# Transposes placed singly inside two matrix products, and a sign product moved behind the next item's product 1

## The diff under test

In bodies 5 to 16 TensorE's order is new; the other bodies keep the old one, apart from product 3. The four transposes of h for the next item stand inside product 1: two of them ahead of its second quarter of three matmuls, one ahead of the third, one ahead of the fourth. Those of h2 stand in the same way inside product 2, in place of one group ahead of it (or in its middle). Product 3 no longer ends body i with tile i-5: it follows product 1 of body i with tile i-6. The programs of the other engines are unchanged.

```diff
--- before.py
+++ after.py
@@ -739,6 +739,29 @@
                 for _ in range(times):
                     t.matmul(ps_prep[1][:], ct_hi[:, 0:P], ct_hi[:, 0:D], start=True, stop=True)
 
+            def transpose_block(ps, src, b, s_done):
+                ins = t.transpose(ps[:, b * P:(b + 1) * P], src[:, b * P:(b + 1) * P], ident[:])
+                if b == KD - 1:
+                    ins.then_inc(s_done, 1)
+
+            def transpose1_in_product1(j, k):
+                if k == 1:
+                    at_least(pe, s_h, j + 1)
+                    at_least(pe, s_hT_lo, j)
+                    transpose_block(ps_hT, h, 0, s_hT_ps)
+                    transpose_block(ps_hT, h, 1, s_hT_ps)
+                elif k > 1:
+                    transpose_block(ps_hT, h, k, s_hT_ps)
+
+            def transpose2_in_product2(j, k):
+                if k == 1:
+                    at_least(pe, s_h2, j + 1)
+                    at_least(pe, s_h2T_lo, j)
+                    transpose_block(ps_h2T, h2, 0, s_h2T_ps)
+                    transpose_block(ps_h2T, h2, 1, s_h2T_ps)
+                elif k > 1:
+                    transpose_block(ps_h2T, h2, k, s_h2T_ps)
+
             def transpose1(j):
                 at_least(pe, s_h, j + 1)
                 at_least(pe, s_hT_lo, j)
@@ -749,9 +772,11 @@
                 at_least(pe, s_h2T_lo, j)
                 transpose(ps_h2T, lambda b: h2[:, b * P:(b + 1) * P]).then_inc(s_h2T_ps, 1)
 
-            def product(ps, hi, lo, expert, blocks=range(KD)):
+            def product(ps, hi, lo, expert, blocks=range(KD), between=None):
 
                 for k in blocks:
+                    if between is not None:
+                        between(k)
                     blk = slice(k * P, (k + 1) * P)
                     c_hi = ct_hi[:, bass.ds(expert * (KD * D) + k * D, D)]
                     c_lo = ct_lo[:, bass.ds(expert * (KD * D) + k * D, D)]
@@ -760,13 +785,13 @@
                     last = t.matmul(ps[:], lo[:, blk], c_hi, start=False, stop=(k == KD - 1))
                 return last
 
-            def product1(i, expert):
+            def product1(i, expert, between=None):
                 at_least(pe, s_hT_lo, i + 1)
                 at_least(pe, s_gu, i)
                 if fixed(i) and i < E:
 
                     pe.wait_ge(s_prep_lo, prep_no[i, KD - 1] + 1)
-                product(ps_z, hT_hi, hT_lo, expert).then_inc(s_z, 1)
+                product(ps_z, hT_hi, hT_lo, expert, between=between).then_inc(s_z, 1)
 
             def transpose_g(i):
                 at_least(pe, s_gu, i + 1)
@@ -803,34 +828,35 @@
 
                 e_now = expert_of(i)
                 e_prev = expert_of(i - 1) if has(i - 1, NI) else None
-                if has(i, NI):
+                steady = not fixed(i) or LAG <= i < LAST_ITEM - 1
+                if not steady:
                     product1(i, e_now)
-                late = fixed(i) and i in (LAG, LAG + 1)
-                if has(i + 1, NI):
+                    if has(i - LAG - 1, NT):
+                        start_product3(i - LAG - 1)
+                        product3(ps_m, h2T_hi, h2T_lo).then_inc(s_m, 1)
                     transpose1(i + 1)
-                if has(i - LAG, NT) and not late:
-                    transpose2(i - LAG)
-                if fixed(i) and i in PREPS:
-                    prep(PREPS[i])
-                if fixed(i) and i == SIGNS:
-                    pe.wait_ge(s_sign16, KD + 1)
-                    pe.wait_ge(s_prep_lo, len(prep_order))
-                    for k in range(KD):
-                        transpose(sign_banks[k][:].bitcast(f16), lambda b: sign16[:, b, k * P:(k + 1) * P], ident16)\
-                            .then_inc(s_sign_ps, 1)
-                if late:
-
-                    start_product2(i - 1)
-                    product(ps_y, gT_hi, gT_lo, e_prev, FIRST_HALF)
-                    transpose2(i - LAG)
-                    product(ps_y, gT_hi, gT_lo, e_prev, SECOND_HALF).then_inc(s_y, 1)
-                elif has(i - 1, NI):
-                    product2(i - 1, e_prev)
-                if has(i, NI):
+                    if fixed(i) and i in PREPS:
+                        prep(PREPS[i])
+                    if fixed(i) and i == SIGNS:
+                        pe.wait_ge(s_sign16, KD + 1)
+                        pe.wait_ge(s_prep_lo, len(prep_order))
+                        for k in range(KD):
+                            transpose(sign_banks[k][:].bitcast(f16), lambda b: sign16[:, b, k * P:(k + 1) * P],
+                                      ident16).then_inc(s_sign_ps, 1)
+                    if has(i - LAG, NT):
+                        transpose2(i - LAG)
+                    if has(i - 1, NI):
+                        product2(i - 1, e_prev)
                     transpose_g(i)
-                if has(i - LAG, NT) and not (fixed(i) and i == LAST_ITEM - 1):
-                    start_product3(i - LAG)
+                    return
+                product1(i, e_now, lambda k: transpose1_in_product1(i + 1, k))
+                if has(i - LAG - 1, NT):
+                    start_product3(i - LAG - 1)
                     product3(ps_m, h2T_hi, h2T_lo).then_inc(s_m, 1)
+                start_product2(i - 1)
+                product(ps_y, gT_hi, gT_lo, e_prev, between=lambda k: transpose2_in_product2(i - LAG, k))\
+                    .then_inc(s_y, 1)
+                transpose_g(i)
 
             pe.wait_ge(s_ident, 1)
             prep(0, range(1))
```

## The computation

```python
def _layernorm(x, axis=-1, eps=1e-05):
    m = jnp.mean(x, axis=axis, keepdims=True)
    v = jnp.var(x, axis=axis, keepdims=True)
    return (x - m) / jnp.sqrt(v + eps)

# _L0_xattn_ref, Wg = Wu = Wd = ctx_2048
    for e in range(E):
        g = jax.nn.silu(jnp.einsum('bsd,fd->bsf', hidden_states, Wg[e]))
        u = jnp.einsum('bsd,fd->bsf', hidden_states, Wu[e])
        y = jnp.einsum('bsf,df->bsd', g * u, Wd[e])
        out = jnp.where((expert_ids == e)[..., None], y, out)

# _L0_ffn_ref, bw = sign(weight) * mean(|weight|, axis=1)
    return jnp.einsum('bsi,oi->bso', x, bw) + bias

# reference
    x = x + _L0_xattn_ref(_layernorm(x, axis=-1), itok_BxS_13_99985, ctx_2048, ctx_2048, ctx_2048)
    x = x + _L0_ffn_ref(_layernorm(x, axis=-1), L0_ffn_weight, L0_ffn_bias)
    return x
```

## Baseline

| what | before |
|---|---|
| time, median of 3 runs | 200.65 us (200.48 to 200.79) |
| span of the profiled execution, first to last instruction | 198.9 us |
| mean granted TensorE clock | 0.991 of full speed |
| PE (TensorE matmul) busy | 178.1 us, 90% |
| DVE (VectorE) busy | 121.1 us, 61% |
| POOL (GpSimd) busy | 117.4 us, 59% |
| ACT (ScalarE) busy | 82.6 us, 42% |
| chain that ended last, by engine | POOL 26%, issue 20%, PE 12%, ACT 5%, DVE 4% |

### Its profile

One profiled execution on the slowest core, in us unless ns is written; L12 is line 12 of the kernel. 1 busy time (PEld: TensorE's weight loads), 2 busy tenths in 40 slices (PEclk: granted clock), 3 DMA queues, 4 the chain that ended last, 5 costly groups with the idle time before them and its releaser, 6 DMA issues.

```text
span 198.9 us, 3852 instructions
## 1 busy us (share of the span) xinstructions
PE 178.1 (90%) x923; PEld 144.4 (73%) x924; DVE 121.1 (61%) x257; ACT 82.6 (42%) x145; POOL 117.4 (59%) x217
## 2 busy tenths in 40 slices
PE   0669999999999989999999999999999999999740
PEld 0567988888888867787878787878778787887430
DVE  4976889663755656565666556464656555555860
ACT  3664576393442536344342424252525334141400
POOL 3766676752062667566667675766757577554650
PEclk9999999999999999999999999999999999999996
DMA  5759983540200010101010100101010101101021
GB/s 146 278 129 350 391 280 120 161 109 0 53 2 3 0 53 3 53 0 53 2 53 0 53 12 40 53 0 53 0 53 0 53 3 54 53 0 56 2 105 53
DMA packets 6173, 14.32 MB, mean 72 GB/s; under 512 B 1296, under 2 KB 1296, under 8 KB 6160
## 3 DMA queue, kind: packets, MB, share of 16 engines
q0 software_dynamic: 2560, 8.39, 12.3%
q1 hardware_dynamic: 3600, 5.78, 8.6%
HBM read 9.97 MB, written 4.20 MB: 71 GB/s over the span
## 4 chain that ended last, share of the span: by engine, by line
POOL 26%; issue 20%; PE 12%; ACT 5%; DVE 4%; POOLq 2%; DVEq 0%; ACTq 0%
POOL rs L281 7%; POOL out_rows L314 6%; POOL out_rows_dram L321 5%; ACT h L408 5%; POOL var L278 3%; POOL nm L296 2%; PE ps_y L760 1%; PE ps_y L758 1%; PE ps_y L759 1%; POOL rs_in L288 1%; PE ps_m L789 1%; PE ps_z L760 1%; PE ps_z L759 1%; PE ps_z L758 1%; PE ps_m L790 1%
## 5 line engine op out<-in xcount | busy, mean ns | idle before, releaser
L408 ACT ACTIVATE h<-xs,nm,rs 128x512 f32<-128x512 f32 (+1 forms) x16 | 13.0, 814 | 51.2 <-POOL nm L296 51.2
L758 PE MATMUL ps_z<-ct_hi,hT_hi 128*128 x76 | 30.6, 402 | 0.0
L760 PE MATMUL ps_z<-ct_hi,hT_lo 128*128 x76 | 30.1, 396 | 0.0
L758 PE MATMUL ps_y<-ct_hi,gT_hi 128*128 x72 | 30.0, 417 | 0.0
L759 PE MATMUL ps_z<-ct_lo,hT_hi 128*128 x76 | 30.0, 394 | 0.0
L388 ACT ACTIVATE h<-xs,nm,rs_in 128x512 f32 x19 | 15.6, 820 | 31.3 <-POOL nm L291 31.2
L760 PE MATMUL ps_y<-ct_hi,gT_lo 128*128 x72 | 28.5, 396 | 0.0
L759 PE MATMUL ps_y<-ct_lo,gT_hi 128*128 x72 | 28.4, 394 | 0.0
L304 POOL TENSOR_TENSOR xs<-xs,bias_bc 128x512 f32 (+1 forms) x14 | 18.1, 1291 | 15.9 <-ACT h L408 14.9
L789 PE MATMUL ps_m<-half_sign,h2T_hi 128*128 128x512 f32 x60 | 25.0, 416 | 1.4 <-DVE h2T_lo L600 1.4
L633 DVE TENSOR_TENSOR gu<-ps_z,silu 128x512 f32<-128x512 f32 x19 | 13.1, 692 | 20.3 <-ACT silu L394 20.3
(11 more groups left out here) (166 smaller groups left out, 347.0 us busy)
## 6 DMA issues: line engine op xcount, KB each, us to landing
nat<-in_ctx_w SPq DMA_DIRECT2D x4, 1024.0 KB, 7.5
nat<-in_weight SPq DMA_DIRECT2D x1, 1024.0 KB, 13.4
xs<-in_x,token_of POOLq DMA_INDIRECT x16, 3.8
bias_bc<-in_bias SPq DMA_DIRECT2D x1, 256.0 KB, 12.7
alpha<-alpha_dram SPq DMA_DIRECT2D x1, 256.0 KB, 3.3
out_rows_dram<-out_rows,out_idx POOLq DMA_INDIRECT x14, 2.8
tid<-in_token_ids SPq DMA_DIRECT2D x1, 8.0 KB, 1.6
alpha_dram<-row_abs SPq DMA_DIRECT2D x1, 2.0 KB, 9.8
```

The source lines that it names most:

```text
L408: a.activation(h2[:], tile_of(xs, j), ACT.Identity, bias=nm2[:], scale=rs2[:]).then_inc(s_h2, 1)
L758: t.matmul(ps[:], hi[:, blk], c_hi, start=(k == 0), stop=False)
L760: last = t.matmul(ps[:], lo[:, blk], c_hi, start=False, stop=(k == KD - 1))
```

## Timing with the edit

Run time went up by 0.54%.

The changed kernel is slower: 201.46 us as the median of 8 runs, against 200.66 us before; the ratio is 1.0054 (95% interval 1.0034 to 1.0074). The ratios here need not be the quotients of the medians (1.0040 here), since in some executions of most kernels the time was 1 us or more above the rest (202.65 and 202.82 us after the change). The span of the profiled execution went from 198.9 to 199.8 us.

A forecast was written before the change was run, and what follows sets the result against it. The prediction took GpSimd, at 9.32 us an item, to bound the loop, not TensorE. A 0.3 us loss at the entry less 0.4 us gained at the exit gave -0.1 us: 200.5 us, range 199.4 to 202.3 us.

The forecast's parts named there:

- GpSimd sets the pace, not TensorE: In the loop: GpSimd and the second norm's activation take 9.32 us an item, TensorE's products and transposes 8.8 us.
- The wait for h2: TensorE's wait ahead of h2's transposes can go as h2's deadline moves later; GpSimd's 9.32 us an item stay.
- The loss at the entry: Where GpSimd waits 3.22 us for statistics after product 2: later h2 transposes, copies ahead of the residual, 0.3 us lost.
- The gain at the exit: Where TensorE takes over at 158.29: a quarter of product 2 (0.70 us) is already done, about 0.4 us left as gain.
- The way to the other side: Late h2 transposes, their copy, norm of h, early transposes of h: at 9.5 us, ten items lose 2 us, 202.4 us.

## Afterwards

### Why the prediction was wrong

The prediction was 200.5 us and no change that matters; the kernel took 201.46 us against 200.66, by these medians 0.4% more. The time lay within the stated range of 199.4 to 202.3 us, but slower had been given 0.34 and no change 0.37.

**The main cause.** With the transposes placed singly, GpSimd has to wait for the statistics of norm 2 while the loop starts up. The last transpose of h2 comes late in product 2, and in bodies 6 and 8 product 2 is later still, since TensorE stalls for h early in product 1 (the transposes of h began 0.72 us after the matmul ahead of them in body 6 and 0.53 us in body 8, as against 0.23 and 0.24 us with h2's transposes as a group, where it did not stall). The low part of h2, which waits for the late copy, and the statistics of norm 1 then stand in VectorE's queue in front of the residual, which is what norm 2's statistics need; GpSimd waited 0.42 us for these in body 6 and 0.26 us in body 8, where it had met no such wait before. Bodies 5, 6 and 8 lost 0.14, 0.34 and 0.16 us, together 0.64 us of the 0.93 us by which the last norms came late. With TensorE's new program untouched and only the statistics of norm 1 moved behind those of norm 2 on VectorE, the kernel took 200.82 us, as against 200.83 for the kernel before on that chip; the same exchange in the kernel before gave 200.74 us. With either set of transposes put back as a group the time was 200.91 us (those of h2) and 200.94 us (those of h); with both put back, so that only the sign product stayed moved, it was 200.69 us against 200.67.

**GpSimd sets the pace, not TensorE: right.** The forecast read 9.32 us an item from the chain through GpSimd and norm 2, and 8.8 us of work on TensorE. After the change the chain still ran at 9.33 us an item. The Trainium skill, in Perfetto Trace Analysis, Identifying the Most-Contended Engine, takes the engine with the highest occupancy for the one to optimize first, and warns that a busy TensorE says little about its limit. This case's trace agrees with the warning (TensorE is 90% busy before and after, and its order was changed for nothing); on occupancy the measurement differs: GpSimd, 59% busy, set the pace ahead of VectorE with 61%, because its short steps and its wait for norm 2 (1.2 us an item) follow one another in a closed loop.

**The wait for h2 goes and is worth nothing: right.** TensorE's waits for h2 fell from 3.4 to 0.7 us. They were the slack of an engine that is faster than the one it waits for.

**The loss at the entry: right in kind, too small, and this is the first step that failed.** The forecast named the path (later transposes of h2, their copies ahead of the residual), put an estimate of 0.3 us on it, with no sum behind it, and counted it once, where GpSimd already waited for the statistics. It cost 0.14 us there, in body 5, but came again in bodies 6 and 8, 0.64 us in all. The slack that it passed over is read from the end of norm 2's statistics in body 6, before and after (timelines of VectorE):

```profile
71.99 0.18 DVE L619 BATCH_NORM_AGGREGATE mv<-bn 128x2 f32<-128x6 f32 x1 [0.18 <-DVE bn L615]
```

```profile
72.90 0.18 DVE L619 BATCH_NORM_AGGREGATE mv<-bn 128x2 f32<-128x6 f32 x1 [0.18 <-DVE bn L615]
```

Before, GpSimd took them 0.48 us after their end (72.17 to 72.65); after, where it waits for them, 0.21 us (73.08 to 73.29). So 0.27 us were slack. The copy of h2 came 1.81 us later after the change (68.80 for 66.99) and the residual 0.92 us later (71.16 for 70.24), of which GpSimd itself was 0.31 us late by then: 0.61 less 0.27 gives the 0.34 us lost. In body 8 the residual came 0.38 us later than GpSimd's own lateness (1.02 less 0.64), against 0.22 us of slack, and 0.16 us were lost; in body 7 it was 0.15 us (0.80 less 0.65) against 0.22, and nothing was.

**The gain at the exit: wrong.** The forecast took 0.4 us for the quarter of product 2 that TensorE has behind it when it takes over from GpSimd. Nothing of it was gained: the norm at 167.34 came 0.91 us later than before and the last one, at 186.96, 0.93 us later. Before, the next activation of norm 2 and TensorE came to the transposes of h2 in body 17 at the same moment (timeline of ScalarE, then the chain, before):

```profile
166.43 0.81 ACT L408 ACTIVATE h<-xs,nm,rs 128x512 f32<-128x512 f32 x1 [3.39 <-POOL nm L296]
```

```profile
167.29 0.66 PE ps_h2T L726 x4
```

The activation ended at 167.24, and TensorE began at 167.29. The chain named TensorE for those 9 us, but GpSimd was level with it. After the change TensorE arrives early and waits (timeline of TensorE):

```profile
168.21 0.66 PE L726 MATMUL ps_h2T<-ident,h 128*128 128x128 f32 x4 [0.50 <-ACT h L408]
```

**The way to the other side that was named: it happened in part, not as priced.** The forecast had a ring from the late copy of h2 over the norm of h to the early transposes of h at 9.5 us an item for ten items, 202.4 us. TensorE did wait for h, 0.7 us in two rows (bodies 6 and 16); but the loop kept its pace, as the norm of h still waited 0.5 to 0.7 us for GpSimd's constants there and not for the copy.

**The sum as measured.** Bodies 5, 6 and 8 give 0.64 us and the exit 0. The remaining 0.29 us of the last norms' 0.93 us lies outside those three bodies: 0.17 us was there at the first activation of norm 2 and ahead of TensorE's first changed instruction (the other kernels, with the same program up to there, stood between -0.04 and 0.27 us at that point), and about 0.1 us came slowly through the loop, which the kernel before with VectorE's exchange showed too (0.14 us). The cause of that drift stays open. The medians of the two sets of runs of the changed kernel lie 0.80 and 0.87 us above the kernel before, so 0.16 to 0.23 us of them is not traced to these waits either.

### What to carry to other kernels

Where another engine sets the pace, a wait that disappears on TensorE is worth nothing, and what counts is what the move makes later: follow each moved output through the in-order queues of the engines that read it, to what the pacing engine waits for, and compare the delay, less what the pacing engine is late itself, with the slack there (here 0.61 us against 0.27 us in body 6). Do that for each body until the pipeline has settled, not for the first alone. Where the chain passes from one engine to another, look whether the one it leaves is level with it at the next meeting point: a gain on the new one is then worth nothing.

### What the runs showed that was not expected

A transpose alone between two matmuls costs TensorE no more than one in a group: with four of them in it (two together, two alone), product 2 of body 6 took 3.21 us (66.09 to 69.30), and product 1 of body 8 together with the group behind it took 3.23 us where only the sign product was moved (78.60 to 81.83). One record of a transpose lasts 0.27 us in both; the Trainium skill, in TensorE: Matmul & The Clock Gate, Part 4: PE-mode transpose, has about 275 ns for a bf16 one within a kernel, and these f32 records agree.

At the head of a loop body TensorE paused when h2's transposes stood singly in product 2: from the gate's transposes to the first matmul of product 1 it was 0.67 us after the change (87.44 to 88.11), and 0.43 us with both sets as groups (87.18 to 87.61). TensorE had slack there, so it cost nothing that these runs show; its cause was not tried.
